# Expert stage: from all eight experts for every token to tokens scattered to rows of their two experts

### Which function is being tuned?

```python
flat = h.reshape(-1, D)                          # 4096 tokens x 128
logits = flat @ gate_W + gate_b
top_v, top_i = jax.lax.top_k(logits, TOP_K)      # TOP_K = 2
w = jax.nn.softmax(top_v, axis=-1)
w_full = jnp.zeros((N, NUM_EXPERTS), flat.dtype) # NUM_EXPERTS = 8
w_full = w_full.at[jnp.arange(N)[:, None], top_i].add(w)
out = jnp.zeros_like(flat)
for e in range(NUM_EXPERTS):
    mid = jax.nn.gelu(flat @ exp_W1[e] + exp_b1[e], approximate=False)   # 128 -> 512
    y_e = mid @ exp_W2[e] + exp_b2[e]                                    # 512 -> 128
    out = out + w_full[:, e:e + 1] * y_e
```

### Which lines change?

At the end of each batch two new pieces follow `choose`. `place` counts, with two small matmuls, which row each token gets in the region of each of its two experts, and `send` has GpSimd scatter the tokens, and beside them the number of their slot in the output, to DRAM by eight indirect DMAs. Early in the program ScalarE's queue fills all 33,280 rows and numbers with blanks by 20 DMAs. After the last batch VectorE makes a table of 23 units: for each its first row and its expert. The experts stage goes through the units: SyncE reads the table into registers, loads the unit's 512 rows, and copies the expert's split weights (1 MB for both) to one of three buffers; TensorE turns the rows, and the rest of the step is as before, except that the output is not weighted but copied and scattered by four indirect DMAs to `y_rows`. The loops are unrolled. At the end all rows of `y_rows` (4 MB) are loaded, and VectorE adds both outputs of each token, with their weights, to the residual in 64 operations of 128x128.

```diff
+    ev[48] += [("place", last)]
+    ev[49] += [("send", last)]
...
+
+UNITS = 2 * B * T // TT + E - 1
+ROWS_ALL = E * B * T + TT
+BLANKS, BLANK_ROWS = 10, ROWS_ALL // 1280
+BLANK_STEP = next(i for i, s in enumerate(STEPS) if s[0]) + 2
...
-        h_keep = nc.dram_tensor("h_keep", [B, D, T], F32).ap()
...
+        sent_rows = nc.dram_tensor("sent_rows", [ROWS_ALL, D], F32).ap()
+        sent_to = nc.dram_tensor("sent_to", [ROWS_ALL, 1], U32).ap()
+        y_rows = nc.dram_tensor("y_rows", [2 * B * T + ROWS_ALL, D], F32).ap()
...
+        w_all = sb("w_all", [128, B * QT, 2])
+        units = sb("units", [128, 2, UNITS], I32)
...
-                    e.wait_ge(ring_act, ACT_AT["xnT4", n - 1])
-                    e.dma_start(h_keep[n - 1], xnT_h[:, :]).then_inc(kept, 16)
...
+                elif kind == "send":
+
+                    if m == 0:
+                        e.wait_ge(blanked, 16 * 2 * BLANKS)
+                    e.wait_ge(sent, 128 * m)
+                    e.iota(send_to[:, :].rearrange("p (q t) -> p q t", t=2).bitcast(I32), [[256, QT], [1, 2]],
+                           base=2 * T * m, channel_multiplier=2).then_inc(to_ready, 1)
+                    e.wait_ge(to_ready, m + 1)
+                    e.wait_ge(xn1_ready, XN1_AT["xnT4", m])
+                    e.wait_ge(row_ready, m + 1)
+                    for q in range(QT):
+                        for t in range(2):
+                            i = 2 * q + t
+                            row = bass.IndirectOffsetOnAxis(row_i[:, i:i + 1], 0)
+                            e.indirect_dma_start(sent_rows[:, :], row, xn1[:, q, :], None).then_inc(sent, 16)
+                            e.indirect_dma_start(sent_to[:, :], row, send_to[:, i:i + 1], None).then_inc(sent, 16)
+
...
+                elif kind == "place":
+
+                    e.wait_ge(hits_ready, m + 1)
+                    o = ring(u)
+                    for i, w in enumerate((before, ones_bf)):
+                        ins = mm(o[:, i * QT * E:(i + 1) * QT * E], w[:, :], hits[:, :, :], start=True, stop=True)
+                    ins.then_inc(ring_ready, 1)
...
+                if step_at == BLANK_STEP:
+                    e.wait_ge(setup_pool, NPOOL)
+                    rows_by, to_by = (v.rearrange("(a p) d -> p a d", p=128) for v in (sent_rows, sent_to))
+                    for i in range(BLANKS):
+                        some = slice(i * BLANK_ROWS, (i + 1) * BLANK_ROWS)
+                        e.dma_start(rows_by[:, some, :], mx1[:, 0, :].unsqueeze(1).broadcast_to([128, BLANK_ROWS, D])).then_inc(blanked, 16)
+                        e.dma_start(to_by[:, some, :], no_row[:, some].unsqueeze(2).bitcast(U32),
+                                    allow_slow_non_contiguous=True).then_inc(blanked, 16)
...
+                elif kind == "place":
+                    b = [bank[:, i * E:(i + 1) * E] for i in range(2 * QT)]
+                    if m == 0:
+                        link(e.tensor_scalar(next_row[:, :], expert_id[:, :], float(B * T), None, ALU.mult))
+                    e.wait_ge(ring_ready, AT[u] + 1)
+                    link(e.tensor_tensor(row_at[:, 0, :], b[0], next_row[:, :], ALU.add))
+                    link(e.tensor_tensor(next_row[:, :], b[2], next_row[:, :], ALU.add))
+                    link(e.tensor_tensor(row_at[:, 1, :], b[1], next_row[:, :], ALU.add))
+                    e.tensor_tensor(next_row[:, :], b[3], next_row[:, :], ALU.add).then_inc(ring_dve, 1)
+                    e.wait_ge(ring_dve, DVE_AT[u])
+                    link(e.tensor_tensor(row_of[:, :, :, :], chosen[:, :, :, :],
+                                         row_at[:, :, :].unsqueeze(2).broadcast_to([128, QT, 2, E]), ALU.mult))
+                    link(e.tensor_reduce(row_f[:, :], row_of[:, :, :, :].rearrange("p q t x -> p (q t) x"), AX.X, ALU.add))
+                    if m > 0:
+                        e.wait_ge(sent, 128 * m)
+                    e.tensor_copy(row_i[:, :], row_f[:, :]).then_inc(row_ready, 1)
 
             for tile, inside, after in STEPS:
                 for u in sum(inside, []) + after:
                     piece(u)
 
...
         layers.close()
-        experts(nc, a, out, x_keep, h_keep, w_all, ident)
-
...
+                def load_h(u):
+                    row = e.value_load(units[0:1, 0, u:u + 1], min_val=0, max_val=E * B * T)
+                    e.dma_start(h_in[:, u % NB, :, :], sent_rows[bass.ds(row, TT), :].rearrange("(q p) d -> p q d", p=128)).then_inc(h_loaded[u % NB], 16)
+                    e.dma_start(to_in[:, u % NB, :].unsqueeze(2), sent_to[bass.ds(row, TT), :].rearrange("(q p) d -> p q d", p=128),
+                                allow_slow_non_contiguous=True).then_inc(h_loaded[u % NB], 16)
+
+                def move_w(u):
+                    x = e.value_load(units[0:1, 1, u:u + 1], min_val=0, max_val=E - 1)
+                    if u < NW:
+                        e.wait_ge(w1_ready, PIECES)
+                    else:
+                        e.wait_ge(y_ready, u - NW + 1)
+                    e.dma_start(w1_now[:, u % NW, :, :].bitcast(F32), w1[:, :, bass.ds(x, 1), :].rearrange("p i x n -> p i (x n)").bitcast(F32)).then_inc(w1_moved[u % NW], 16)
+                    if u < NW:
+                        e.wait_ge(w2_ready, PIECES)
+                    e.dma_start(w2_now[:, u % NW, :, :].bitcast(F32), w2[:, :, bass.ds(x, 1), :].rearrange("p i x n -> p i (x n)").bitcast(F32)).then_inc(w2_moved[u % NW], 16)
+
...
+                for u in range(1, NB):
+                    load_h(u)
+                e.dma_start(acc[:, :, :, :].rearrange("p b q d -> p b (q d)"), x_keep.rearrange("b p n -> p b n")).then_inc(acc_loaded, 16)
+                for u in range(NW):
+                    move_w(u)
+                for u in range(NB, UNITS):
+                    move_w(u - 1)
+                    e.wait_ge(h_turned, u - NB + 1)
+                    done(e, u - NB)
+                    load_h(u)
...
+                move_w(UNITS - 1)
+                done(e, UNITS - 2)
+                done(e, UNITS - 1)
+                for i in range(4):
+                    for b in range(GB):
+                        m = i * GB + b
+                        e.dma_start(y_in[m // 8][:, m % 8, :, :],
+                                    y_rows[2 * T * m:2 * T * (m + 1), :].rearrange("(q p t) d -> p q (t d)", q=QT, t=2)).then_inc(y_loaded[i], 16)
...
+                for u in range(UNITS):
+                    e.wait_ge(h_loaded[u % NB], 32 * (u // NB + 1))
+                    e.wait_ge(down_used, u + 1)
+                    for q in range(4):
+                        e.indirect_dma_start(y_rows[:, :], bass.IndirectOffsetOnAxis(to_in[:, u % NB, q:q + 1], 0),
+                                             y_out[:, u % 2, q, :], None).then_inc(scattered[u % 2], 16)
...
+                def turn_h(u):
+                    e.wait_ge(h_loaded[u % NB], 32 * (u // NB + 1))
+                    if u > 0:
+                        e.wait_ge(h_ready, u)
+                    for q in range(4):
+                        ins = e.transpose(turned[:, q * 128:(q + 1) * 128], h_in[:, u % NB, q, :], ident[:, :])
+                    ins.then_inc(h_turned, 1)
...
+                turn_h(0)
+                ups(0, (0, 1))
+                turn_h(1)
+                ups(0, (2, 3))
+                for u in range(UNITS):
+                    if u + 1 < UNITS:
+                        ups(u + 1, (0, 1))
+                    downs(u)
+                    if u + 2 < UNITS:
+                        turn_h(u + 2)
+                    if u + 1 < UNITS:
+                        ups(u + 1, (2, 3))
+                    turn(u)
...
+                for m in range(B):
+                    e.wait_ge(added, m // GB + 1)
+                    e.dma_start(out[m].rearrange("(q p) d -> p q d", p=128), acc[:, m, :, :]).then_inc(stored, 16)
+                e.wait_ge(stored, 16 * B)
...
+                def give(u):
+                    e.wait_ge(down_ready, u + 1)
+                    if u > 1:
+                        done(e, u - 2)
+                    e.tensor_copy(y_out[:, u % 2, :, :], down[:, :, :]).then_inc(down_used, 1)
...
+                e.wait_ge(acc_loaded, 16)
+                for i in range(4):
+                    e.wait_ge(y_loaded[i], 16 * GB)
+                    for t in range(2):
+                        for m in range(i * GB, (i + 1) * GB):
+                            for q in range(QT):
+                                ins = e.scalar_tensor_tensor(acc[:, m, q, :], y_in[m // 8][:, m % 8, q, t * D:(t + 1) * D],
+                                                             w_all[:, m * QT + q, t:t + 1], acc[:, m, q, :], ALU.mult, ALU.add)
+                        if t == 0:
+                            ins.then_inc(first_added, 1)
+                            e.wait_ge(first_added, i + 1)
+                    ins.then_inc(added, 1)
 
```

(250 more changed lines are left out.)

43 lines of the change are left out of this document (25 added, 18 removed).

### What does the profiler show before the change?

How to read it: one execution, slowest core, us unless ns; L and a number is a source line. 1 busy time by engine, 2 the same in 40 slices (tenths; PEclk the granted TensorE clock), 3 DMA queues, 4 the chain that set the end, 5 groups by cost and what they waited for, 6 DMA issues and landing times. The chain is left out here.

```text
span 4851.9 us, 73358 instructions
## 1 busy us (share of the span) xinstructions
PE 4526.9 (93%) x27826; PEld 2898.0 (60%) x27826; DVE 2946.3 (61%) x5886; ACT 2659.3 (55%) x5172; POOL 1233.7 (25%) x1118
## 2 busy tenths in 40 slices
PE   6899999999999999999999999999999999896999
PEld 4565656565656556565656565565656565444777
DVE  5356574756666565647566665656575666364776
ACT  2346465555555464655555554646555555655777
POOL 3341404232322414041323223140413232000000
PEclk9999999999999999999999999999999999987999
DMA  1000000000000000000000000000000000001000
GB/s 45 2 8 2 8 3 2 7 4 8 4 8 4 8 4 8 3 5 5 4 8 4 8 4 8 4 8 3 6 3 4 8 3 1 3 3 46 18 15 12
DMA packets 22782, 37.87 MB, mean 8 GB/s; under 512 B 2514, under 2 KB 17522, under 8 KB 22450
## 3 DMA queue, kind: packets, MB, share of 16 engines
q1 hardware_dynamic: 20018, 27.09, 1.6%
q0 software_dynamic: 1344, 4.20, 0.3%
q10 hardware_dynamic: 1088, 2.10, 0.1%
HBM read 27.09 MB, written 6.29 MB: 7 GB/s over the span
## 5 line engine op out<-in xcount | busy, mean ns | idle before, releaser
L916 ACT ACTIVATE probs<-st 123x512 f32<-123x512 f32 (+2 forms) x2688 | 1507.1, 602 | 1090.2 <-PE st L662 669.0
L1171 DVE TENSOR_REDUCE mpart<-rg 128x1 f32<-128x400 f32 (+1 forms) x3072 | 1613.9, 570 | 386.7 <-PE rg L762 219.5
L531 POOL TENSOR_TENSOR prob_sum<-prob_sum,probs 123x1024 f32<-123x1024 f32 (+1 forms) x384 | 932.2, 2428 | 1111.4 <-ACT probs L916 1084.5
L762 PE MATMUL rg<-k,q 128*128 128x400 f32 (+1 forms) x2048 | 736.6, 405 | 102.8 <-POOL q L568 33.7
L762 PEld LDWEIGHTS rg<-k,q 128*128 128x128 f32 x2048 | 381.9, 191 | 378.8 <-DVE mpart L1171 125.5
L666 PE MATMUL st<-q,k 128*123 128x512 f32 (+1 forms) x1664 | 544.0, 407 | 1.4 <-ACT q L996 1.1
L703 PE MATMUL av<-probs,v 123*9 123x256 f32 (+1 forms) x6656 | 515.9, 381 | 0.0
L698 PE MATMUL av<-probs,v 123*64 123x256 f32 (+1 forms) x3328 | 450.7, 392 | 0.0
L657 PE MATMUL st<-q_hi,ctx_hi 128*123 128x512 f32 (+1 forms) x832 | 396.6, 477 | 6.7 <-DVE neg_shift L1190 6.7
L760 PE MATMUL rg<-ctx_hi,q_hi 128*128 128x400 f32 (+1 forms) x1024 | 394.9, 414 | 5.8 <-ACT v L953 3.0
L553 POOL TENSOR_TENSOR veps<-mv,eps 128x2 f32<-128x2 f32 x96 | 18.9, 197 | 1394.3 <-DVE mv L1092 1392.9
(11 more groups left out here) (237 smaller groups left out, 6876.8 us busy)
## 6 DMA issues: line engine op xcount, KB each, us to landing
scratch<-in_ctx SPq DMA_DIRECT2D x16, 799.5 KB
x_in<-in_x SPq DMA_DIRECT2D x16, 128.0 KB, 2.1
h_keep<-xnT_h SPq DMA_DIRECT2D x16, 128.0 KB, 1.7
x_keep<-xr SPq DMA_DIRECT2D x16, 128.0 KB, 1.8
h_raw<-h_keep SPq DMA_DIRECT2D x8, 256.0 KB, 2.8
w_raw<-in_w ACTq DMA_DIRECT2D x4, 512.0 KB, 8.2
w_raw<-in_w POOLq DMA_DIRECT2D x4, 512.0 KB, 11.9
acc<-x_keep SPq DMA_DIRECT2D x8, 256.0 KB, 2.7
```

What stands on the lines that cost most here:

```text
L531: e.tensor_tensor(prob_sum[0:n, g, :], prob_sum[0:n, g, :], probs[0:n, s % 2, :], ALU.add).then_inc(sum_done, 1)
L762: mm(o, q1[:, g, h, qs], k1[:, g, cols], start=True, stop=True).then_inc(ring_ready, 1)
L916: e.activation(probs[0:n, s % 2, half * 512:(half + 1) * 512], st[0:n, k % 3, :], ACT.Exp, scale=SCALE0 if layer == "s0" else SCALE1).then ...
L1171: e.tensor_reduce(held[:, hq, part:part + 1], bank[:, 0:MXW[part]], AX.X, ALU.max).then_inc(ring_dve, 1)
```

### How fast was the old version?

| what | before |
|---|---|
| median of 3 runs | 4856.36 us (4855.98 to 4857.76) |
| the profiled execution, its own time | 4853.97 us |
| its span | 4851.9 us |
| mean granted TensorE clock | 0.985 |
| busy share of the span: TensorE, VectorE, ScalarE, GpSimd | 93%, 61%, 55%, 25% |

### What happened to the run time?

About level: a run takes 0.23% more time than it did.

The kernel after the change takes 4867.58 us (median of 12 runs, 4863.12 to 4872.98) against 4856.95 us before: a ratio of 1.0023, 95% interval 1.0014 to 1.0032. The forecast was 4718 us.

What follows compares the result with a forecast made beforehand. The prediction took TensorE to bound the experts stage, so fewer steps would save time almost in full: 4856 - 232 (fewer steps) + 94 (added work) = 4718 us, range 4660 to 4800.

Steps and rivals of the forecast that it cites:

- The step that failed: Early fill by ScalarE's queue: blanks pass beside the first batch without holding ScalarE and cost little, held likelier.
- the other case: Early fill: ScalarE is held while issuing blanks, attention stops, kernel about 4,975 us; slower by over 0.2% had chance 0.09.
- The price of the blanks: Early fill with blanks: 66,560 packets at 62 ns each, 258 us of all engines.
- The units: Experts stage: 23 steps at an estimated 7.5 us, 172 us in all, which removes 232 us.
- Placing, scattering and the table: After the last expert choice: placing, eight scatters at about 0.94 us, their landing and the table add 13 us.
- the slower start of the stage: Before the first expert matmul: loading the residual beside the weights and copying the first units' weights add about 13 us.
- The closing pass with the drain: After the last scatter lands: 4 MB load near 18 us, 64 additions 22 us, partly overlapped, then store; 38 us with drain.
- The new pieces in 16 batches: In the 16 batches, where TensorE is over 90% busy: about 2 us each, 30 us added.

### Why was the prediction wrong?

**The main cause.** From the last choice of experts on, the change gains 141.6 us: 196.1 on the steps, less 27.3 for a slower start of the stage and 27.2 for the closing pass. Ahead of it the change loses 153.1 us, and 143.4 of them early in the program, where ScalarE issues 20 DMAs that fill 33,280 rows and slot numbers with blanks. ScalarE is held for 146.4 us in the middle of the first score tiles; its exponentials stop, TensorE waits 139.8 us for one of them, and the first batch's router comes 143.4 us late. With the same 20 DMAs issued by SyncE the kernel took 4721.8 us instead of 4867.6, 2.75% faster than the kernel before.

**The step that failed** is the judgement that the DMA queue would likely take the blanks without holding ScalarE, so that they pass beside the first batch. The prediction had named the other case as the strongest way to a slower kernel, put it at about 4,975 us, and gave slower only 9 in 100. The traces of before had issues of at most about a microsecond, but for DMAs of far fewer packets; they bore out nothing for 3,328 packets in one DMA. In the trace of after only the first of the 20 issues took 0.43 us, and the 19 behind it 3 to 13 us, with the DMA engines full: the issuing engine moved at the pace of the transfers. The Trainium skill says in "DMA: Bandwidth & Descriptors", Issuing engines are not separate DMA queues, that issuing from several engines saves only the time to initiate a DMA, "which is usually small relative to the DMA itself". Here it was not small: the issues together took nearly as long as the transfers, and moving them to an idle engine was worth 143.5 us between the profiled executions. The Trainium skill's "Perfetto Trace Analysis", What "DMA-bound" means, does name the sign, an issuing engine's track that is solid DMA slices; the trace agrees, with slices from 90 to 237 us. The Trainium skill calls that window descriptor generation and not data movement; but with the slot numbers in runs of 104 bytes a DMA of only 128 of them took 4.2 to 13.2 us to issue, so an issue waited for what was queued ahead of it. Whether for room in a queue or for those descriptors to be made, no run here shows.

**The price of the blanks** was put at 258 us, 66,560 packets at the mean 62 ns of the main queue over 16 engines. The hold was 146.4 us, a mean of 35 ns of one engine for each packet. With the slot numbers in runs of 104 bytes, 32,000 four-byte packets fewer, the hold was 66.7 us and the kernel took 4785.2 us: 79.8 us less, or 40 ns on one engine for each packet taken away. What is left gives at most 32 ns for each packet of 512 bytes, so one of four bytes cost no less.

**The units** (512 rows of one expert each, 23 in all) were put at 7.5 us and took 9.1. That TensorE would bound them, as it bounds the old steps, was wrong for this version: a unit's load waited for the landing of the scatter four units back, and the loop of load, turn, Gelus, copy and scatter took 18.6 us for two units. With eight small buffers for the slot numbers instead of four, TensorE was busy throughout a stretch of 50 us, the 23 units took 163.4 us instead of 208.3, and the kernel 4818.9 us. So the estimate of 172 us for all units is close to what the stage gives without that wait. A kernel with both, SyncE's issues and eight buffers, was not run.

**The other terms.** Placing, scattering and the table were put at 13 us and the slower start of the stage at 13 as well. The sum measured 27.3, but by the first weight load of GpSimd, which parts the two, it was 18.4 and 8.9. The closing pass with the drain was put at 38 us: 27.2 for the pass, the drain being counted with the units. The new pieces in 16 batches were put at 30 us: 10; that they mostly found gaps is likely and not shown. Without the hold the sum came out close, 4718 forecast and 4721.8 with the blanks issued by SyncE, but in part by luck: the slow units (+36) make up for the cheaper pieces and pass (-31).

### What carries over to other kernels?

A DMA is not free for the engine that issues it: count its packets and those queued ahead of it, and give a series of DMAs of thousands of packets to an engine that has nothing to do until the transfers are over. Lay small elements out so that each partition writes one run. When a load reuses a buffer that a later stage still reads, the wait closes a loop over the whole pipeline; give that small buffer more copies before making anything faster.

### What did the runs show of the hardware?

- Issuing a DMA of 3,328 packets took 0.43 us as the first of twenty (0.41 from SyncE) and up to 13.5 us behind another one, on ScalarE's and on SyncE's queue alike (13.37 and 13.47 us for the second issue). A DMA of 128 packets took 4.2 to 13.2 us behind one of 3,328.
- Filling the DMA engines (share 0.97, 124 GB/s) for 147 us took nothing from the compute engines: TensorE was busy 125.0 us of it, against 124.7 with the queues idle.
- While TensorE was idle, from 105 to 237 us, its granted clock was 0.50, the lower of its two levels (1.2 of 2.4 GHz). With TensorE at work again it was 0.50 from 237 to 240 us, 0.69 from 240 to 244, and 1.00 from there to 300 us.
- An indirect DMA of 128 rows took GpSimd 0.96 us, with 0.30 us to the next.
